# Scoring moved into the gated unit's last steps, and the last mixing moved from VectorE to TensorE

### What is the reference?

```python
x = x + _L1_gnn_ref(_layernorm(x), ...)                  # third block, ends in the gated unit:
    r, z = sigmoid(i_r + h_r), sigmoid(i_z + h_z)
    n = tanh(i_n + r * h_n)
    return (1.0 - z) * n + z * h
x = x + _L1_ffn_ref(_layernorm(x)[None], ...)[0]         # fourth block
    gate_logits = x @ gate_w + gate_b                    # the scoring
    topk_vals, topk_idx = top_k(gate_logits, 2)
    topk_w = softmax(topk_vals)
    ...                                                  # the experts
    moe = sum(topk_w[..., None] * sel, axis=2)           # the last mixing
    y = x + moe
    return (y - mean(y)) / sqrt(var(y) + EPS) * gamma + beta
```

### What was edited?

`score_rows` goes. Its work moves into `gru`: from step 14 on, VectorE normalizes one to three finished tiles at the end of each step, TensorE turns and multiplies them behind its own products, and ScalarE copies the turned tiles between its copy for the unit and the sigmoid. The square roots are taken in three parts (tiles 0 to 11, 12 to 19, 20 to 24); for the first two ScalarE loads the table of the square root and then that of the sigmoid again. The remaining tiles follow the loop. The loop of `gru` is unrolled from step 12. In `combine`, ScalarE writes two diagonal matrices of a tile's weights, TensorE adds both weighed expert rows and the token in PSUM with three matmuls, and VectorE starts with the statistics.

```diff
+SOLID = 12
+PART_A, PART_B = 12, 20
+NORMED_AT = {14: (0,), 15: (1, 2), 16: (3,), 17: (4, 5), 18: (6,), 19: (7, 8), 20: (9,), 21: (10, 11), 22: (12, 13, 14),
+             23: (15, 16), 24: (17,)}
+TURNED_AT = {15: (0,), 16: (1, 2), 17: (3,), 18: (4, 5), 19: (6,), 20: (7, 8), 21: (9,), 22: (10, 11), 23: (12, 13), 24: (14,)}
+TAIL = 15
...
-def score_rows(nc, cst, dr, tag, x, stats, E, router, router_bias, tokens, logit, beta):
...
-        mixed, out, small = pair("mixed", [P, D]), pair("out", [P, D]), pair("small", [P, 10])
-        normal, scale, w_loaded = pair("normal", [P, D]), sb("gamma", [P, D]), sem("w_loaded")
+        weigh = [pair(f"weigh{c}_", [P, P]) for c in range(2)]
+        out, small, normal = pair("out", [P, D]), pair("small", [P, 10]), pair("normal", [P, D])
+        scale, w_loaded = sb("gamma", [P, D]), sem("w_loaded")
+        ps = [ctx.enter_context(nc.psum_tensor(tag + f"ps{b}", [P, BANK], F32)) for b in range(B)]
...
-                    sp.wait_ge(taken, t + 1)
+                    sp.wait_ge(mixed, t + 1)
...
+                    if not early(t - 1):
+                        store(t - 1, b - 1)
+
+                def store(u, b):
+                    sp.wait_ge(ready, u + 1)
...
+            @block.tensor
+            def _(pe):
+                def step(k, b):
+                    t = k * B + b
+                    pe.wait_ge(got[b], k * 32 + 32)
+                    pe.wait_ge(weights_ready, t + 1)
+                    if not early(t - B):
+                        pe.wait_ge(centred, t - (B - 1))
+                    for c in range(2):
+                        nc.tensor.matmul(ps[b][:, 0:D], weigh[c][b % 2][:], y[b][c][:], start=c == 0, stop=False)
+                    nc.tensor.matmul(ps[b][:, 0:D], cst.ident[:], tile_of(tokens, t), start=False, stop=True).then_inc(mixed, 1)
+
+                loop(pe, step)
...
+                def spread_weights(t, b):
+                    if not early(t - 2):
+                        act.wait_ge(mixed, t - 1)
+                    nc.scalar.activation(weigh[0][b][:], cst.ident[:], ACT.Copy, scale=plan.weight[0][:, bass.ds(t, 1)])
+                    nc.scalar.activation(weigh[1][b][:], cst.ident[:], ACT.Copy,
+                                         scale=plan.weight[1][:, bass.ds(t, 1)]).then_inc(weights_ready, 1)
+
                 def step(k, b):
-                    act.wait_ge(var_ready, k * B + b + 1)
+                    t = k * B + b
+                    if not past(t + 2):
+                        spread_weights(t + 2, b % 2)
+                    act.wait_ge(var_ready, t + 1)
                     norm_root(nc, cst, small[b % 2]).then_inc(std_ready, 1)
...
                 def norm_of(u, b):
-                    nc.vector.scalar_tensor_tensor(normal[b][:], mixed[b][:], small[b][:, 6:7], scale[:], ALU.subtract,
+                    nc.vector.scalar_tensor_tensor(normal[b % 2][:], ps[b][:, 0:D], small[b % 2][:, 6:7], scale[:], ALU.subtract,
                                                    ALU.mult).then_inc(centred, 1)
...
-                    dve.wait_ge(got[b], k * 32 + 32)
-                    nc.vector.scalar_tensor_tensor(mixed[d][:], y[b][0][:], plan.weight[0][:, bass.ds(t, 1)],
-                                                   tile_of(tokens, t), ALU.mult, ALU.add).then_inc(begun, 1)
+                    dve.wait_ge(mixed, t + 1)
+                    nc.vector.bn_stats(small[d][:, 0:6], ps[b][:, 0:D])
                     if behind:
                         if early(t - 2):
                             dve.wait_ge(w_loaded, 16)
                         inverse_of(t - 1, before_d)
-                        norm_of(t - 1, before_d)
-                    dve.wait_ge(begun, t + 1)
-                    nc.vector.scalar_tensor_tensor(mixed[d][:], y[b][1][:], plan.weight[1][:, bass.ds(t, 1)], mixed[d][:],
-                                                   ALU.mult, ALU.add).then_inc(taken, 1)
+                        norm_of(t - 1, (b - 1) % B)
+                    dve.drain()
+                    nc.vector.bn_aggr(small[d][:, 6:8], small[d][:, 0:6]).then_inc(var_ready, 1)
                     if behind:
-                        dve.wait_ge(inverted, t)
-                        dve.wait_ge(centred, t)
                         last_of(t - 1, before_use, before_d)
-                    dve.wait_ge(taken, t + 1)
-                    nc.vector.bn_stats(small[d][:, 0:6], mixed[d][:])
-                    dve.drain()
-                    nc.vector.bn_aggr(small[d][:, 6:8], small[d][:, 0:6]).then_inc(var_ready, 1)
 
...
-        loop = lambda engine, step: tile_loop(engine, step, n=B, ahead=1)
+        loop = lambda engine, step: tile_loop(engine, step, n=B, ahead=NT - SOLID)
...
+        ps_s, ps_l = pb("ps_s", [P, 2, KD, P]), pb("ps_l", [P, NT, E])
+        turned_home = lambda u: ps_s[:, u % 2] if u < TAIL else ps_t[u % 2][:, 0]
...
+        parts_of = [slice(0, PART_A), slice(PART_A, PART_B), slice(PART_B, NT)]
...
                 loop(sp, step)
+                for u in range(NT):
+                    sp.wait_ge(kept, u + 1)
+                    sp.dma_start(dr.tokens[rows(u), :], tile_of(tokens, u)).then_inc(stored, 16)
+                sp.wait_ge(stored, 16 * NT)
...
+                def turn_token(u, copied):
+                    pe.wait_ge(kept, u + 1)
+                    if copied > 0:
+                        pe.wait_ge(sT_ready, copied)
+                    for c in range(KD):
+                        last = nc.tensor.transpose(turned_home(u)[:, c, :], tokens[:, u, c * P:(c + 1) * P], cst.ident[:])
+                    last.then_inc(s_turned, 1)
+
+                def score(u):
+                    pe.wait_ge(sT_ready, u + 1)
+                    for c in range(KD):
+                        last = nc.tensor.matmul(ps_l[:, u, :], scoreT[u % 2][:, c, :], s_weights[:, c, :],
+                                                start=c == 0, stop=c == KD - 1, skip_group_check=True)
+                    last.then_inc(scored, 1)
+
+                def score_some(t):
+                    for u in TURNED_AT.get(t - 1, ()):
+                        score(u)
+                    together = TURNED_AT.get(t, ())
+                    for u in together:
+                        turn_token(u, together[0])
+
                 turn(0, 1)
-                loop(pe, step)
+                pe.wait_ge(r_loaded, 32)
+                def step_and_score(k, b):
+                    step(k, b)
+                    if isinstance(k, int):
+                        score_some(k * B + b)
+
+                loop(pe, step_and_score)
+                score_some(NT)
+                for u in range(TAIL, NT + 1):
+                    if u < NT:
+                        turn_token(u, u - 1)
+                    if u > TAIL:
+                        score(u - 1)
...
+                def deviation(i):
+                    act.wait_ge(measured, i + 1)
+                    nc.scalar.activation(dev[:, parts_of[i]], stats[:, parts_of[i], 1], ACT.Sqrt, bias=cst.eps[:]).then_inc(
+                        dev_ready, 1)
+
+                def copy_token(u, last):
+                    act.wait_ge(s_turned, last + 1)
+                    if u >= 2:
+                        act.wait_ge(scored, u - 1)
+                    nc.scalar.copy(scoreT[u % 2][:], turned_home(u)).then_inc(sT_ready, 1)
+
                 def step(k, b):
                     t, d = k * B + b, b % 2
                     if not past(t + 1):
                         if not (at_start(k) and b == 0):
                             act.wait_ge(product, t)
                         copy_turned(t + 1, 1 - d)
+                    if isinstance(t, int):
+                        beside(t)
                     act.wait_ge(pre_ready, t + 1)
                     nc.scalar.activation(gate[d][:], pre[d][:], ACT.Sigmoid).then_inc(gate_ready, 1)
+                    if past(t + 1):
+                        for u in range(TAIL, TAIL + 3):
+                            copy_token(u, u)
                     act.wait_ge(cand_ready, t + 1)
                     nc.scalar.activation(new[d][:], cand[d][:], ACT.Tanh).then_inc(new_ready, 1)
 
+                def beside(t):
+                    if t in (PART_A + 1, PART_B + 1):
+                        nc.scalar.preload_act_table(ACT.Sqrt)
+                        deviation(0 if t == PART_A + 1 else 1)
+                        nc.scalar.preload_act_table(ACT.Sigmoid)
+                    together = TURNED_AT.get(t, ())
+                    for u in together:
+                        copy_token(u, together[-1])
+
                 copy_turned(0, 0)
                 loop(act, step)
+                nc.scalar.preload_act_table(ACT.Sqrt)
+                for u in range(TAIL + 3, NT):
+                    if u == PART_B:
+                        deviation(2)
+                    copy_token(u, u)
...
+                    if not isinstance(t, int):
+                        return
```

(142 more changed lines are left out.)

1 line of the change is left out of this document (removed).

### What does the profiler show before the change?

How to read it: one execution, slowest core, us unless ns; L and a number is a source line. 1 busy time by engine, 2 the same in 40 slices (tenths; PEclk the granted TensorE clock), 3 DMA queues, 4 the chain that set the end, 5 groups by cost and what they waited for, 6 DMA issues and landing times. The chain is left out here.

```text
span 1739.9 us, 33589 instructions
## 1 busy us (share of the span) xinstructions
PE 1467.4 (84%) x8498; PEld 1030.0 (59%) x8498; DVE 871.0 (50%) x2495; ACT 472.7 (27%) x1227; POOL 337.8 (19%) x391
## 2 busy tenths in 40 slices
PE   4795899999999999947999947998997759999910
PEld 3675654467445855527998923444664649999810
DVE  6897742233223377773222257213887542222258
ACT  2564410012001311113444423001222414444411
POOL 3000210012000300013454510000000514554420
PEclk9755999999999999977999979998999559999965
DMA  4000321133112322222324267102221344423344
GB/s 124 0 0 1 107 88 49 50 94 115 49 48 76 125 88 84 84 89 76 108 93 141 71 193 223 59 27 79 72 65 38 129 136 145 136 96 99 128 130 128
DMA packets 134631, 158.51 MB, mean 91 GB/s; under 512 B 16930, under 2 KB 119699, under 8 KB 134259
## 3 DMA queue, kind: packets, MB, share of 16 engines
q1 hardware_dynamic: 122642, 125.59, 23.0%
q0 software_dynamic: 11840, 32.12, 6.0%
q10 hardware_dynamic: 96, 0.20, 0.0%
HBM read 103.12 MB, written 57.93 MB: 93 GB/s over the span
## 5 line engine op out<-in xcount | busy, mean ns | idle before, releaser
L885 PE MATMUL layer_ps<-parts,counts 128*128 128x512 f16 x1875 | 409.1, 379 | 1.2 <-issue 0.6
L885 PEld LDWEIGHTS layer_ps<-parts,counts 128*128 (+1 forms) x1875 | 183.2, 98 | 217.8 <-issue 2.7
L1526 ACT ACTIVATE experts_hT<-experts_ps_h,experts_b_col 128x128 f32<-128x128 f32 x456 | 160.0, 367 | 130.5 <-PE experts_ps_h L1501 75.3
L1509 PE MATMUL experts_ps_y<-experts_rows,experts_hT 128*128 128x256 f32 x688 | 166.4, 383 | 2.2 <-ACT experts_hT L1526 1.5
L1464 POOL DMA_INDIRECT chosen<-experts_y,experts_row x116 | 114.9, 991 | 153.5 <-issue 145.9
L1509 PEld LDWEIGHTS experts_ps_y<-experts_rows,experts_hT 128*128 128x128 f32 x688 | 122.6, 190 | 21.2 <-ACT experts_hT L1526 6.7
L1453 POOL DMA_INDIRECT experts_fetched<-tokens,experts_index x120 | 116.4, 970 | 79.0 <-issue 61.7
L786 POOL TENSOR_TENSOR parts<-layer_rest,gru_rows 128x256 f32 (+2 forms) x75 | 54.6, 728 | 391.9 <-DVE layer_rest L761 391.9
L947 DVE COPY layer_total<-layer_ps 128x256 f32<-128x256 f32 x75 | 31.8, 424 | 183.4 <-PE layer_ps L885 180.4
L1501 PEld LDWEIGHTS experts_ps_h<-experts_xT,experts_rows 128*128 128x128 f32 x976 | 120.0, 194 | 4.1 <-DVE experts_xT L1542 0.9
L1501 PE MATMUL experts_ps_h<-experts_xT,experts_rows 128*128 128x128 f32 x976 | 120.6, 277 | 0.5 <-DVE experts_xT L1542 0.5
(11 more groups left out here) (307 smaller groups left out, 2039.2 us busy)
## 6 DMA issues: line engine op xcount, KB each, us to landing
experts_rows<-in_L_ffn_w SPq DMA_DIRECT2D x32, 512.0 KB
gru_rows<-x SPq DMA_DIRECT2D x75, 128.0 KB, 2.2
own<-layer_own SPq DMA_DIRECT2D x75, 128.0 KB, 1.7
layer_own_in<-own SPq DMA_DIRECT2D x75, 128.0 KB, 2.1
h<-layer_out SPq DMA_DIRECT2D x50, 128.0 KB, 1.7
gru_rows<-h SPq DMA_DIRECT2D x50, 128.0 KB, 2.1
gru_rows<-chosen SPq DMA_DIRECT2D x50, 128.0 KB, 2.4
combine_y<-chosen SPq DMA_DIRECT2D x50, 128.0 KB, 2.1
```

Of the source, the lines that this page charges most:

```text
L885: last = nc.tensor.matmul(ps[b][:], cst.counts[:, s, bass.ds(t * P, P)], parts[:, s, :], start=s == 0, stop=s == NT - 1)
L1509: last = nc.tensor.matmul(ps_y[:, 0:D], hT[:, c, :], down[b][:, c, :], start=c == 0, stop=c == KH - 1)
L1526: nc.scalar.activation(hT[:, c, :], ps_h[c][:, 0:P], function, bias=b1_col[:, bass.ds(e * KH + c, 1)]).then_inc(hT_ready, 1)
```

### What were the times without the change?

| what | before |
|---|---|
| time, median of 3 runs | 1741.27 us |
| profiled execution: its own time, its span | 1741.66 us, 1739.9 us |
| TensorE, VectorE, ScalarE, GpSimd busy | 84%, 50%, 27%, 19% |
| last instruction of the gated unit begins / last of the scoring begins | 1344.39 us / 1381.00 us |
| first instruction of the routing behind them | 1383.33 us |
| one step of the gated unit, from one `gru_pre` to the next | 5.58 us (1326.28, 1331.88, 1337.46) |
| last mixing: first two loads issued / last store issued | 1670.26 us / 1734.82 us |
| one tile of the last mixing, from one `combine_normal` to the next | 2.32 us (1717.38 to 1719.70) |

### What did the forecast say?

TensorE was taken to bound the gated unit and VectorE the last mixing. From 1741 us, 16 us for the scoring and 15 us for the mixing were subtracted, giving 1710 us, range 1701 to 1727 us.

### Did it help?

The edit saved 1.7% of the run time.

The change takes the kernel from 1740.83 us (median of 4 runs, 1740.1 to 1742.39) to 1711.88 us (median of 4 runs, 1710.38 to 1713.94). The ratio is 0.9829, with a 95% interval of 0.9813 to 0.9845: about 29 us, or 1.7%, less. The profiled executions have spans of 1739.9 us and 1709.0 us, 30.9 us apart.

The account below looks back on a forecast made before the run.

Parts of the forecast that it names:

- The scoring: 16 us forecast: Scoring stage before the routing: 36.6 us go; 9.5, 2 and 9 us come back, a net gain of 16 us.
- The step that TensorE does this work inside the unit at half the price: Gated unit, bounded by TensorE: 15 tiles at half of 1.25 us add about 9.5 us.
- The swaps: Two ScalarE table swaps in the unit, about 3 us each, fall where it waits for VectorE; 2 us charged for both.
- The tail: Behind the unit: root, five normalizations and some seven tiles to turn and score at about 1.2 us, 9 us.
- The last mixing: 15 us forecast: Last mixing at the kernel's end: 20 us won from VectorE's passes, less 5 us for TensorE's cold start.
- The step that two passes of 0.48 us leave VectorE: Last mixing: VectorE sets the pace, 2.32 us a tile; with overlapped starts both passes are worth 0.8 us.
- The pace: Last mixing: a tile falls from 2.32 us to about 1.55 us, 20 us in all.
- TensorE's cold start: Start of the last mixing: TensorE begins cold at nearly 3 us a tile; 5 us taken off the gain.
- The way to the other side: TensorE at 1.2 GHz: mixing 12 us more, unit's last ten steps 50 us more, near 1790 us; slower has chance 0.05.

### Why was the prediction right?

The forecast was 1710 us, and 1711.88 us was measured. The main cause is twofold. The scoring's stage of 36.6 us went, and a unit that ends 11.1 us later and a tail of 11.0 us came in its place. And a tile of the last mixing takes 1.69 us instead of 2.44 us, since two passes left VectorE. Each part was measured by itself. With the scoring moved into the gated unit alone the kernel took 1723.89 us (0.9910 of the time before), and with the last mixing on TensorE alone 1726.45 us (0.9930). Both mechanisms were as forecast. That the sum came within 2 us is partly luck, because in each half terms of the wrong size cancel.

**The scoring: 16 us forecast, 15.1 us in the trace.** The forecast was that the stage of 36.6 us goes, that 9.5 us come back as TensorE work inside the unit, 2 us for the table swaps and 9 us as a tail. The step that TensorE does this work inside the unit at half the price was right: up to the unit's last step it cost 7.9 us for 14 tiles turned and 12 scored, about 0.6 us a tile, at a granted clock of 1.00, against 1.25 us of TensorE at 0.50 in the old stage. The unit ends 11.1 us later, which is 1.4 us at its start, these 7.9 us, and 1.7 us in its last step. So 36.6 - 1.4 - 7.9 - 1.7 - 11.0 (the tail) = 14.6 us are won up to the last logits, and 0.5 us more between these and the routing. Four terms were of the wrong size or missing, and most of their errors cancel:

- The swaps cost the steps nothing. One takes ScalarE 1.28 + 0.30 + 1.28 us, but the step that holds it took 6.66 us (1327.25 to 1333.91), the same as a step with as many tiles and no swap (6.66 us, 1314.16 to 1320.82), and the earlier swap lies in a step of 5.60 us (1277.14 to 1282.74), as short as those without. TensorE sets the step, and VectorE has the previous tile to finish while ScalarE is away. The Trainium skill's page "ScalarE: Activation LUTs", section "What ACT_TABLE_LOAD costs", puts a switch of sets at about 2.66 us, a load of 1283 ns and a drain of 1380 ns. An estimate from that page for the four switches is 10.6 us. The trace agrees on the load (1.28 us) but shows no drain behind it: the load at 1277.04 us is followed by the root at 1278.33 us. The measurement decides.
- The unit's own tanh in its last step was delayed, which the forecast left out. It stands in ScalarE's program behind the copies of three tiles of the tail, one of which had only just been normalized, and began 6.46 us after the step's first VectorE operation, against 4.58 us before. The unit ended 1.7 us later for it. With all tiles scored behind the unit, where those three tiles were ready early, it began after 4.57 us.
- The tail took 11.0 us, not 9. The root of the last five tiles stands behind the copies of two others in ScalarE's program, and came at 1358.39 us, 2.9 us after the statistics that it needs (1355.46 us); five tiles at 1.17 us follow. The size of the root's wait was left out.
- Three loads for the scoring, issued ahead of the unit's own, were left out. The first turn begins 1.9 us later, and 1.4 us of it remain. This is read from the trace; no run moved the loads.

The forecast did not say how much of this the place of the tiles is worth. With no tile scored inside the unit's steps the kernel took 1718.15 us, and the last logits came 9.9 us ahead of the old stage, against 14.6 us in the whole change. In these two executions two thirds of that gain are thus the seam between the stages: no barrier, no first root, and a tail that begins while the unit's last step runs, which were not measured apart. The other 4.7 us come from placing 15 tiles inside the steps at 2.4 GHz. By the medians that is 6.3 us and by the ratios 8.9 us, so its share lies between a third and a little over half.

**The last mixing: 15 us forecast, 15.5 us in the trace.** The step that two passes of 0.48 us leave VectorE, and that this sets the pace, was right. With two such passes put back, and all else of the change kept, 18 us came back and a tile took 2.45 us. Two terms were mis-sized and cancel. The pace was forecast at 1.55 us a tile and is 1.69 us from the first statistics to the last. Before, those 24 intervals took 58.6 us (1673.81 to 1732.39), 2.44 us each: 2.32 us, as the forecast had it, holds within one turn of the loop, but where the loop turns, after every fourth tile, an interval was some 0.4 us longer, and one load at the start was waited for. After, they took 40.5 us. That is 18.1 us, not 20. Against that, TensorE's cold start was put at 5 us, and the whole start came out about 2.4 us longer (the first statistics come 5.9 us after the first load, 3.5 us before). Only the first tile ran slow, 3.0 us at a granted clock of 0.55, and from 1661 us on the clock was 1.00.

Two limits that overlap keep the pace above VectorE's own 1.49 us, and TensorE is nearly as full, with 1.5 us of products a tile (24.0 us for 97 instructions, six to a tile). With the later loads left out it was 1.67 us inside the rolled loop; with the loop written out and all loads kept it stayed at 1.77 us, as in the change, with waits for stores and loads. Neither edit alone moved the time beyond its interval, and how the two divide the rest stays open.

**The way to the other side** was a TensorE that stays at 1.2 GHz, through the mixing and in the unit's last steps, near 1790 us. Neither happened: the windows show 1.00 in both.

### What carries over to other kernels?

A short stage between two barriers costs more than its work: of the 15 us won at the scoring, roughly half to two thirds came from taking away the seam to the stage ahead, and the rest from placing tiles inside its steps. In an engine's program, look at what stands behind new work that waits: here the unit's last tanh and the last root stood behind copies of tiles, and the unit's first loads behind three new ones. An estimate from the traces of the most that another order could win is 1.7, 2.9 and 1.4 us for the three; none was tried. When work leaves the engine that sets the pace, look for the next limit before counting on its bare sum: here 1.49 us of VectorE became 1.69 us, held by the loop's own cost and the transfers, and taking one of these away left the time as it was.

### What did the runs show of the hardware?

- A table load of ScalarE took 1.283 us in all four loads inside the unit, and the next operation began 10 to 20 ns behind it (as 1326.31 + 1.283 us, and the root at 1327.61 us).
- The same five VectorE operations took 1.67 us a tile inside a rolled loop and 1.49 us written out, in the last mixing with its later loads left out, where no transfer was waited for. Before the change the loop cost less, and in another place: 2.40 us a tile over its 16 tiles (1684.74 to 1723.21 us), with 2.32 us within a turn and 2.75 to 2.78 us where it turns, against 2.29 us behind it (1725.51 to 1727.80 us).
- With all tiles scored behind the unit, TensorE stayed at a granted clock of 0.50 for 26 us of turning and scoring in which it was busy for 25.3 us, while in the mixing of the changed kernel it rose from 0.55 to 1.00 within the first tiles and kept 1.00 while busy for 24 of 28 us.
- With the mixing written out, loads and stores of 128 KB ran at 224 GB/s and a DMA share of 0.74 (1665 to 1694 us), and single ones came late enough to hold an engine for 0.6 to 1.6 us. Without the later loads the traffic was 77 GB/s at a share of 0.23 (1667 to 1693 us), and no engine waited for a transfer there.
